# Score matmuls ahead of the transposes in each step of an attention loop, on eight cores

### What does this kernel compute?

```python
scores = einsum('bihd,bjhd->bhij', Q, K) / sqrt(32)
scores = scores + (soul_bias + log(adjacency + EPS))[:, None]    # layer 0; 2 and 3 have biases of their own
attn = softmax(scores, axis=-1)
out = einsum('bhij,bjhd->bihd', attn, V).reshape(B, N, D)
```

### What was edited?

Within a step the scores of unit `s + 1` come first, and the transposes of unit `s - 3` second. Nothing is added or taken away, and the other engines' programs and all semaphore counts are as they were.

```diff
             def attention(a, meanwhile):
                 scores(a, 0)
                 for s in range(LAST_STEP + 1):
+                    if s + 1 < UNITS:
+                        scores(a, s + 1)
                     u = s - LAG
                     if 0 <= u < UNITS:
 
                         pe.wait_ge(a_exp, exps_before[a] + u + 1)
                         turn_probs((a, "P", u), probs[:, u % PROBS, :], u)
-                    if s + 1 < UNITS:
-                        scores(a, s + 1)
                     group, m = (s - 11) // 8, (s - 11) % 8
```

### What did one profiled run look like?

How to read it: one execution, slowest core, us unless ns; L and a number is a source line. 1 busy time by engine, 2 the same in 40 slices (tenths; PEclk the granted TensorE clock), 3 DMA queues, 4 the chain that set the end, 5 groups by cost and what they waited for, 6 DMA issues and landing times.

```text
span 593.8 us, 11759 instructions; the slowest of 8 cores (588.3 to 593.8 us)
## 1 busy us (share of the span) xinstructions
PE 556.0 (94%) x4538; PEld 375.7 (63%) x4538; DVE 482.6 (81%) x900; ACT 447.4 (75%) x773; POOL 182.7 (31%) x136
## 2 busy tenths in 40 slices
PE   6988999999997998889999999899997899999994
PEld 4555666666676874566676666556865566667662
DVE  4689999999759977699989998573267998998986
ACT  4479999998735545599989898495156998998970
POOL 1022827262533417844445230220150030300001
PEclk8889999999999998799999999999997999999999
DMA  8895403030202324712020200200057020200002
GB/s 235 231 272 193 132 11 125 19 108 20 72 1 85 128 72 124 191 42 72 1 72 2 64 9 10 64 1 1 1 146 208 1 73 1 72 2 1 3 1 71
DMA packets 21222, 43.62 MB, mean 73 GB/s; under 512 B 2224, under 2 KB 9136, under 8 KB 20912
## 3 DMA queue, kind: packets, MB, share of 16 engines
q1 hardware_dynamic: 21168, 42.89, 24.7%
HBM read 35.54 MB, written 7.34 MB: 72 GB/s over the span
## 4 chain that ended last, share of the span: by engine, by line
PE 63%; DVE 12%; ACT 10%; issue 7%; DMA 5%; SPq 1%; POOL 1%; DVEq 0%; POOLq 0%; ACTq 0%
PE bank_tr L800 25%; PE bank_o L828 14%; PE bank_sc L791 11%; PE bank_sc L454 10%; ACT probs L1071 4%; DVE probs L1193 3%; DMA spill<-pt 2%; DVE pt L1247 2%; ACT pt L1038 2%; PE bank_tr L864 2%; DVE probs L1409 2%; DMA k_cat<-spill 1%; DMA pt<-in_x_cols 1%; ACT pt L499 1%; ACT pt L500 1%
## 5 line engine op out<-in xcount | busy, mean ns | idle before, releaser
L1193 DVE CUSTOM_DVE_ANT_0 probs<-bank_sc,ring_adj 128x1024 f32<-128x1024 f32 x192 | 232.7, 1215 | 6.0 <-PE bank_sc L791 6.0
L1071 ACT ACTIVATE probs<-probs,low_units 128x1024 f32<-128x1024 f32 x192 | 220.7, 1149 | 22.0 <-DVE low_units L1193 19.6
L800 PE MATMUL bank_tr<-ident,probs 128*128 128x128 f32 x1600 | 223.4, 280 | 8.3 <-ACT probs L1134 3.3
L800 PEld LDWEIGHTS bank_tr<-ident,probs 128*128 128x128 f32 x1600 | 183.7, 143 | 70.3 <-issue 32.2
L1247 DVE COPY pt<-bank_tr 128x512 f32<-128x512 f32 x192 | 132.0, 688 | 30.1 <-PE bank_tr L800 27.3
L1038 ACT ACTIVATE pt<-bank_tr 128x512 f32<-128x512 f32 x208 | 122.3, 592 | 23.9 <-PE bank_tr L800 22.9
L791 PE MATMUL bank_sc<-k_cat,q_cat 96*128 96x512 f16 x384 | 117.8, 390 | 10.7 <-DMA k_cat<-spill 6.3
L828 PE MATMUL bank_o<-pt,v_sb 128*32 128x256 f32 x1536 | 101.5, 385 | 1.7 <-ACT pt L1038 1.7
L828 PEld LDWEIGHTS bank_o<-pt,v_sb 128*32 128x32 f32 x1536 | 40.9, 109 | 54.2 <-issue 34.8
L791 PEld LDWEIGHTS bank_sc<-k_cat,q_cat 96*128 96x128 f16 x384 | 37.4, 100 | 19.0 <-DVE low_units L1193 7.4
L676 POOL TENSOR_SCALAR ring_adj<-ring_adj 128x1024 f32<-128x1024 f32 x8 | 22.0, 2766 | 69.8 <-DMA ring_adj<-in_adj 69.8
(11 more groups left out here) (111 smaller groups left out, 565.4 us busy)
## 6 DMA issues: line engine op xcount, KB each, us to landing
ring_adj<-in_adj SPq DMA_DIRECT2D x32, 512.0 KB, 5.2
staged<-in_w_late SPq DMA_DIRECT2D x15, 256.0 KB, 2.8
spill<-pt SPq DMA_DIRECT2D x12, 256.0 KB, 3.7
k_cat<-spill SPq DMA_DIRECT2D x12, 256.0 KB, 6.5
spill<-pt SPq DMA_DIRECT2D x6, 512.0 KB, 7.2
q_cat<-spill SPq DMA_DIRECT2D x18, 128.0 KB, 4.0
q_cat<-spill SPq DMA_DIRECT2D x9, 256.0 KB, 4.6
k_cat<-spill SPq DMA_DIRECT2D x12, 128.0 KB, 3.8
```

The lines of the kernel that those rows point to most:

```text
L800: last = pe.transpose(bank_tr[:, turn.bank((*key, i)), q * P:(q + 1) * P], src[:, (4 * i + q) * P:(4 * i + q + 1) * P], ident[:, :])
L1071: act.activation(probs[:, s % PROBS, :], probs[:, s % PROBS, :], ACT.Exp, scale=-1.0, bias=low_units[:, s % PROBS:s % PROBS + 1], accum_ou ...
L1193: dve.tensor_tensor_reduce(probs[:, u % PROBS, :], bank_sc[:, 2 * (u % 2):2 * (u % 2) + 2, :], ring_adj[:, tile % 4, :], -1.0, BIG, ALU.ad ...
```

### How fast was the old version?

| what | value |
|---|---|
| time, median of 3 runs | 597.59 us (596.92 to 599.39) |
| profiled execution | 595.6 us; span of the slowest core 593.8 us |
| PE, DVE, ACT busy, whole span | 94%, 81%, 75% |
| PE, DVE, ACT busy, 300 to 320 us (second attention) | 20.00, 18.93, 19.25 us of 20 |
| granted clock of TensorE, 300 to 320 us | 1.00 |
| DVE, start of one bias (300.66) to start of the next (302.40), no wait between them | 1.74 us |
| start of eight transposes (302.66) to start of VectorE's copy of them (303.79) | 1.13 us |
| eight steps by the chain of waits (88.48 to 104.30, 104.30 to 120.12) | 15.82 us |

### What did the forecast say?

TensorE was taken to set the attention loop's pace, VectorE close behind; no work is removed, and a lost lead of 0.3 us a group over 24 groups makes 7 us, for 604.5 us, 1.2% slower, range 592 to 615 us.

### Faster or slower?

The kernel now needs 1.5% more time.

The kernel with the scores first took 607.34 us (606.08 to 609.91), against 598.49 us for the kernel before on the same chip: ratio 1.015, 95% interval 1.0098 to 1.0203. It is slower by some 9 us. The profiled execution's slowest core spans 608.1 us, and the mean span of the eight cores goes from 592.0 to 604.5 us. That pair shows more than the medians do, since the profiled execution of the kernel after is the slowest of its four (609.91 us; over the four the mean span is 602.4 us).

A forecast was written before the change was run, and what follows sets the result against it.

The forecast's parts named there:

- 0.3 us a group: In the attention loop, the estimated net loss for each group of eight steps: 0.3 us.
- its sum of 15.1 us: TensorE's attention loop: four steps without products at 1.31 us and four with products at 2.46 us make 15.1 us.
- the chain: Attention loop, end of a bias through signal, weight load, scores and transposes to VectorE's next copy: 1.7 us.
- 24 groups make 7 us: Whole attention loop: a net loss of 0.3 us a group, over 24 groups, makes the kernel 7 us slower.
- The strongest way to the other side: Cheaper neighbours on TensorE save 0.15 us in 96 heavy steps, 14 us, for 583 us; chance of over 0.5% faster 0.23.

### Why was the prediction right in sign and size, and which part of the loss it missed?

The whole change measured 1.5% slower (607.34 us), where 604.5 us, 1.2% slower, was predicted.

The main cause of the loss is TensorE's wait, at the scores, for VectorE's bias of two units earlier, a wait that now holds up the transposes too. Once the loop runs, it costs TensorE 0.50 us in each group of eight units, and in the second and third attention a group takes 15.95 us in place of 15.49. About as much again, over the three attentions, is lost ahead of their first products, where the same order leaves VectorE without a copy to do.

**Right: the mechanism in the loop.** The prediction said that transposes put behind the scores' wait for the bias of unit s - 1 lose TensorE the lead that light steps (those without products) build, that VectorE then stalls by 0.3 to 0.6 us and TensorE idles for the bias in the next light step. So it goes in the trace: VectorE's copies wait for transposes 8.4 us in 18 waits between 272 and 378 us (6.3 us in 13 before), and TensorE's matmuls wait 0.50 us for the bias in the second of two light steps, 6 times in the part of each attention from its first to its last products, where it never waited before. These three stretches, 110.3, 113.8 and 113.8 us before, took 111.1, 116.5 and 116.5 us: 6.1 us more. With the new order only from step 12 on, the steps that can have products, they were the same 111.1, 116.5 and 116.5 us and the kernel 0.63% slower. With VectorE's bias instruction cut to half, which shortens VectorE's step and leaves TensorE's work as it is, the wait of 0.50 us was gone and the two orders' stretches were 0.8 us apart in place of 6.1 us. So this part of the cause is shown: the wait for the bias ahead of the transposes, in a loop where VectorE is nearly as slow as TensorE.

**Right in the mean only: 0.3 us a group.** Over 24 groups 6.1 us make 0.25 us, near the 0.3 us of the prediction, which took all groups to be alike. They are not: a group lost 0.44 to 0.46 us in the second and third attention and 0.13 us in the first. The 15.82 us for eight steps that the prediction set beside its sum of 15.1 us were the first attention's, where the old order had a delay of 0.35 us a group that the new one hasn't; in the second the same group took 15.49 us.

**Right: the chain.** 1.7 us from the end of a bias to the next copy was predicted, and 1.58 us is seen in the middle of the second attention (0.06 us to the scores where 0.15 was counted, 0.45 to the transposes, 1.07 to the copy where 1.13 was), nearly as long as VectorE's own copy and bias (1.74 us between the starts of two biases).

**Wrong, and the cause of about half of the loss: "24 groups make 7 us" as the whole sum.** It took the loop as steady and left out its first steps. That the total still came near, 7 us forecast and about 9 measured, is in part luck. With the new order in steps 0 to 11 alone, where there are no products to pace TensorE, the kernel was 0.76% slower, and the time from an attention's first scores to its first products was 26.7, 23.8 and 23.2 us, against 23.4, 22.1 and 21.8 us in the old order. Most of the loss sits in two steps. In step 3 the first transposes stand behind the scores of unit 4 and so behind the bias of unit 2; on core 3 VectorE had nothing to do for 1.34 us before its first copy of the second attention, 0.47 us before the change. VectorE and ScalarE are the busy ones in these steps, so I take it that the time can't be made up. In step 7 the transposes of unit 4 stand behind the scores of unit 8, whose keys come by DMA: on core 7 VectorE idled 4.06 us there in the first attention, 2.98 us before the change, and from the start of those scores to their bias it took 3.07 us, mean of eight cores, where it took 1.10 us. With these two steps back in the old order, 0.17% of the 0.76% was left. How the loss divides between the two steps was not tried; in the first attention the 2 us more behind the scores of unit 8 are over half of the 3.3 us that its start lost.

**Part of that, not separated: TensorE's clock.** At some of the starts TensorE's granted clock falls to the lower of its two levels, 1.2 GHz, and the work there runs slow (a transpose takes 0.42 us there and 0.27 us at the higher level). Third attention, core 3 (window; busy us of PE, PEld, DVE, ACT, POOL; granted clock; DMA share; GB/s), the kernel before and then the kernel after:

```profile
448.00:450.00 2.00, 1.46 (x11) 0.95 (x10) 2.00 (x5) 2.00 (x5) 0.00 (x0) 1.00 0.63 155
450.00:452.00 2.00, 1.45 (x12) 1.01 (x10) 2.00 (x4) 2.00 (x5) 0.00 (x0) 1.00 0.92 239
```

```profile
459.00:461.00 2.00, 1.89 (x8) 1.22 (x8) 1.47 (x4) 1.53 (x4) 0.00 (x0) 0.50 1.04 253
461.00:463.00 2.00, 2.00 (x9) 1.45 (x9) 0.91 (x2) 1.72 (x3) 0.00 (x0) 0.50 1.04 237
```

The kernel after had waited for 0.80 and 0.44 us between its first scores here; that before had waited 0.90 and 0.54 us and kept its clock, but went on to transposes one score earlier. The clock also fell in the second attention of this core in the kernel before, so its drop isn't the change's alone. The Trainium skill, "TensorE: Matmul & The Clock Gate", section "What's actually happening", says that the array's clock is gated by how busy TensorE has been; these two traces don't settle that, as TensorE had been about as busy in both kernels ahead of these rows (1.10 us of 446 to 448 before, 1.21 us of 455 to 457 after). The clock alone doesn't make the loss: in the third attention three cores of the kernel after had a mean granted clock of 0.92 to 0.93 from first scores to first products and took 22.7 to 23.3 us, while four cores of the kernel before with the same clock took 21.5, 21.7, 21.7 and 23.6 us.

**The strongest way to the other side was over-sized.** It said that cheaper neighbours could save 0.15 us in each of 96 heavy steps, 14 us. A heavy step, one with products, went from 2.46 to 2.41 us, so 0.05 us, and not even that is gained in each of the 96: with VectorE's bias cut to half, where TensorE doesn't wait, a group of eight steps took 15.46 us in the old order and 15.41 in the new in the first attention, 15.49 and 15.41 in the second where no output projection was in it, so 0.05 to 0.08 us a group, 1 to 2 us in 24 groups. The 6.1 us are net of it. Its price came from distances to one neighbour only; the transposes before products cost 0.97 us where 0.87 us before scores had been read.

A try that kept the transposes ahead of the wait but put the products between them and the scores was 0.80% slower too, through VectorE waiting for scores (8.2 us in 17 waits between 272 and 378 us). That is a new wait, and doesn't speak for or against the cause above.

### What carries over to other kernels?

When two pieces of work share an engine's queue, put the one whose inputs are ready ahead of the one that may have to wait, above all where the engine behind it is nearly as slow and needs both. But what that engine waits for must not stand late either: with the products put ahead of the scores the kernel was 0.80% slower. Look at the first steps of a loop on their own, since the waits there are other ones (a pipeline not filled, a DMA): two start-up steps cost nearly as much here as all the steady ones.

### What did the runs show of the hardware?

A queue's order is kept even where the later work is ready: on core 7, with the keys of unit 8 not landed, the transposes of unit 4, whose exponential had ended at 42.95 us, did not start until 49.27 us, after the scores at 48.44 (VectorE's 4.06 us wait above). The Trainium skill says the same of matmuls, that they start and end in program order ("TensorE: Matmul & The Clock Gate", section "The mechanism").

That the order of neighbours on TensorE moves the distance between starts was not expected to this degree: 16 products took 1.00 us whether transposes or scores followed, eight transposes 0.87 us before scores and 0.97 us before products, and 0.93 us after products.
